# A gate's product with 16 moving columns in place of 128

**Profiler page.** How to read it: one execution, slowest core, us unless ns; L and a number is a source line. 1 busy time by engine, 2 the same in 40 slices (tenths; PEclk the granted TensorE clock), 3 DMA queues, 4 the chain that set the end, 5 groups by cost and what they waited for, 6 DMA issues and landing times. The chain is left out here.

```text
span 2190.9 us, 50340 instructions
## 1 busy us (share of the span) xinstructions
PE 1963.8 (90%) x17795; PEld 1651.8 (75%) x17795; DVE 1404.5 (64%) x3499; ACT 1151.8 (53%) x2049; POOL 649.1 (30%) x676
## 2 busy tenths in 40 slices
PE   4588998988998998999899897589999999999998
PEld 3466776776776776777777676478898998998997
DVE  6466776766776776777767665365666655666654
ACT  2254564555555555565555554355555545555543
POOL 3124334334334334334334331102112112112112
PEclk8699999999999999999899898689999999999999
DMA  9976756656656656656656644123322223322221
GB/s 268 254 211 192 192 153 190 192 147 181 180 175 185 190 160 185 192 160 189 194 150 189 195 132 137 41 81 100 120 78 94 84 79 101 106 79 93 82 80 35
DMA packets 205225, 320.12 MB, mean 146 GB/s; under 512 B 18502, under 2 KB 187071, under 8 KB 198928
## 3 DMA queue, kind: packets, MB, share of 16 engines
q1 hardware_dynamic: 192784, 286.32, 45.3%
q0 software_dynamic: 12288, 31.48, 4.6%
HBM read 201.04 MB, written 118.00 MB: 146 GB/s over the span
## 5 line engine op out<-in xcount | busy, mean ns | idle before, releaser
L625 DVE TENSOR_REDUCE M<-psS 128x4 f32<-128x512 f32 x512 | 349.4, 686 | 210.3 <-PE psS L1012 196.8
L539 ACT ACTIVATE PT<-psS,group_scale 128x512 f32<-128x512 f32 x512 | 343.4, 695 | 200.1 <-PE psS L995 197.3
L1192 POOL DMA_INDIRECT out_dram<-yo,ids x128 | 134.4, 1050 | 634.3 <-DVE yo L1310 603.5
L1227 ACT ACTIVATE hf<-psH,bias 128x512 f32<-128x512 f32 x256 | 176.2, 688 | 264.0 <-PE psH L94 227.7
L995 PE MATMUL psS<-Qs,Ks 99*128 99x128 bf16 x2048 | 215.9, 232 | 94.2 <-DMA Qs<-Mparts 85.1
L92 PE MATMUL psY<-w_high,h_high 128*128 128x256 f32 x1024 | 289.8, 283 | 0.0
L94 PE MATMUL psY<-w_low,h_high 128*128 128x256 f32 x1024 | 286.4, 280 | 0.0
L93 PE MATMUL psY<-w_high,h_low 128*128 128x256 f32 x1024 | 286.2, 279 | 0.0
L422 POOL TENSOR_TENSOR parts<-deep,parts 128x512 bf16<-128x512 f32 x128 | 147.9, 1157 | 442.6 <-ACT parts L468 442.6
L1252 DVE TENSOR_TENSOR h_low<-hf,h_high 128x512 fp32r<-128x512 f32 x256 | 177.5, 693 | 149.0 <-ACT h_high L1230 149.0
L995 PEld LDWEIGHTS psS<-Qs,Ks 99*128 99x128 bf16 x2048 | 149.8, 104 | 136.5 <-issue 78.4
(11 more groups left out here) (187 smaller groups left out, 4267.6 us busy)
## 6 DMA issues: line engine op xcount, KB each, us to landing
Qs<-qparts_dram SPq DMA_DIRECT2D x192, 256.0 KB
Ks<-kparts_dram SPq DMA_DIRECT2D x192, 256.0 KB
qparts_dram<-parts SPq DMA_DIRECT2D x64, 384.0 KB, 3.6
kparts_dram<-parts SPq DMA_DIRECT2D x64, 384.0 KB, 2.8
rows_dram<-empty_row SPq DMA_DIRECT2D x16, 1040.0 KB, 16.2
rows<-rows_dram SPq DMA_DIRECT2D x32, 520.0 KB, 3.7
wide<-in_x SPq DMA_DIRECT2D x32, 512.0 KB, 4.3
xr<-in_x SPq DMA_DIRECT2D x32, 512.0 KB, 4.3
```

The costliest lines, as they stand in the source:

```text
L539: nc.scalar.activation(PT[t % 2][:, 4 * k:4 * k + 4, :], psS2[k % 2][:], ACT.Exp, scale=group_scale[st.par(0)][:, t:t + 1]).then_inc(exp_d ...
L625: nc.vector.tensor_reduce(M[:, t, 4 * k:4 * k + 4], psS1[k % 2][:], AX_X, ALU.max).then_inc(max_done, 1)
L1227: nc.scalar.activation(hf[m % 2][:], psH[m % 4][:], ACT.Relu, bias=bias[p][:, m:m + 1]).then_inc(hf_kept, 1)
```

**Timings so far.**

| what | value |
|---|---|
| median of 3 runs | 2195.72 us |
| the profiled execution | 2192.69 us, span 2190.9 us, granted clock 0.935 |
| TensorE matmul busy | 1963.8 us, 90% |
| TensorE weight load busy | 1651.8 us, 75% |
| VectorE / ScalarE / GpSimd busy | 1404.5 / 1151.8 / 649.1 us |
| matmuls of the gate | 512, first at 154.9 us, last at 1410.1 us |
| matmul of the gate, min / median / max | 274 / 276 / 583 ns |

**Reference program.**

```python
x = x + xattn(layernorm(x), ctx_768, mask, Wq, Wk, Wv, Wo)     # x: 128 x 128 x 256
x = x + ffn(layernorm(x), Wg, bg, W1, b1, W2, b2)

def ffn(x, Wg, bg, W1, b1, W2, b2):                             # D 256, H 1024, E 16
    xf = x.reshape(-1, 256)
    score = softmax(xf @ Wg + bg, axis=-1)                      # 16384 x 16
    gate, idx = max(score, axis=-1), argmax(score, axis=-1)
    onehot = one_hot(idx, 16)
    pos = sum((cumsum(onehot, axis=0) - 1) * onehot, axis=-1)
    keep = pos < 1024
    buf = scatter of the kept rows of xf to (idx, pos)
    y = relu(buf @ W1 + b1) @ W2 + b2                           # by expert
    return where(keep, y[idx, pos] * gate, 0)
```

**Change tried.** The tile of the gate's weights is 16 columns wide instead of 128 and is no longer cleared first. The gate's matmul moves 16 columns and writes 16 columns of the result bank, at the same places as before. VectorE reads the same 16 columns of each 128.

```diff
-        wg = sb("wg", [P, DC, P])
+        wg = sb("wg", [P, DC, E])
...
                 dve.wait_ge(weights_loaded, 96)
-                nc.vector.memset(wg[:], 0.0)
...
-                chain.link(nc.vector.tensor_copy(wg[:, :, 0:E], lg[:, 0:DC, :]))
+                chain.link(nc.vector.tensor_copy(wg[:], lg[:, 0:DC, :]))
...
                 for b in range(G):
                     for c in range(DC):
-                        last = nc.tensor.matmul(psA[1][:, b * P:(b + 1) * P], x2T[:, c, b * P:(b + 1) * P], wg[:, c, :],
+                        last = nc.tensor.matmul(psA[1][:, b * P:b * P + E], x2T[:, c, b * P:(b + 1) * P], wg[:, c, :],
                                                 start=(c == 0), stop=(c == DC - 1))
                 last.then_inc(lg_done, 1)
```

**Outcome.** Run time went up by 0.63%.

The changed kernel takes 2210.78 us (median of 4 runs, 2206.13 to 2213.34) where the kernel before takes 2195.85 us (4 runs, 2191.90 to 2201.74). The ratio is 1.0063, with a 95% interval of 1.0035 to 1.0092: slower by 15 us.

The account below looks back on a forecast made before the run. TensorE's stream was taken to bound the attention stage, weight loads the gate: 0.2 to 0.26 us a step, 6 to 8 us in all, at most three quarters kept (4 to 6 us), giving 2190 us, between 2171 and 2199 us.

Parts of the forecast that it names:

- the sum for 2190 us: Attention stage: 6 to 8 us saved over 32 gates, of which three quarters at most stay, 4 to 6 us.
- a way to the slower side: TensorE's array nearly idle, or waiting longer, gets the lower clock more often: 10 to 15 us, near 2207 us; chance 0.10.
- the stage's boundary: End of the attention stage, about 1410 us: a longer TensorE wait there could bring the lower clock more often.
- The bound by the loads: Gate's matmuls: loading 128 f32 columns takes 105 to 112 ns, nearly a pair's 118 ns, so loads bound the stretch.
- The rival by which the loads need half of that: Gate: a pair falls to about 60 ns, the step wins 0.9 us, ending near 2168 us; no separate chance given.
- The size of the gain: Gate, each of 32 steps: 0.2 to 0.26 us saved, 6 to 8 us in all.
- the shorter last one: Last of the gate's 16 matmuls: moving fewer columns there saves about 0.1 us a step.
- The giving back by waits: Attention stage: an earlier TensorE waits longer for the transfer of the maxima's rows; three quarters at most of the gain stay.
- The small edits at the start: Kernel start: dropped memset and narrower copy, fractions of a microsecond on an idle start.

**Why the prediction was wrong.**

The forecast was 2190 us, a small gain, with a range of 2171 to 2199 us. The time is 2210.78 us, slower and outside the range. A gate is here the run of 16 matmuls that scores the experts, once in each of 32 steps.

**The main cause.** With 16 moving columns TensorE's lower clock, 1.2 GHz, is granted in or just behind a gate in 9 of 32 steps. With 128 columns that happens in none. Each such fall makes its step 1.80 us longer (42.84 us against 41.04 us), 16.2 us in all, while the shorter gates save 2.6 us. Moving 128 columns again with the small tile kept gives 2198.31 us, equal to the kernel before within the measurement. Moving 16 out of the old wide tile gives 2215.42 us. So it is the moved columns, not the tile. With 64 columns the gate is as short as with 16 (1.83 against 1.81 us) and the clock falls at no gate: 2199.45 us. With 16 columns in four groups of four matmuls, and other matmuls between them, it falls at two gates: 2201.49 us. These counts are each from one traced execution. The mean clock of all executions goes with them: 0.924 to 0.926 with the change, 0.915 to 0.928 with 16 columns out of the wide tile, 0.926 to 0.930 in four groups, 0.928 to 0.933 with 64 or 128 columns again.

**The step that failed** is the one that took the clock as unchanged: the sum for 2190 us has no term for it. In the traced execution the nine falls cost 16.2 us. The prediction named the array, nearly idle for 1.7 us at each gate (or a longer wait at the stage's boundary), as a way to the slower side that ends near 2207 us, and gave slower by over 0.5% a chance of 0.10. Its first half and its price were close to what was measured; the stage's boundary was not it, as the stretch from the last gate to the end grew by 0.8 us only. The chance was far too low. The trace of before held half a hint: from 150 to 1400 us the clock fell 30 times, about once a step. But each of these falls came behind idle time of TensorE, at least 2.09 us of the 4 us before it, and at the nine gates it was 0.14 us at most. So that trace showed a clock that is ready to fall, and no fall without idle time. What was new is that the change cut the moving columns to an eighth for 1.8 us of every step without making these 1.8 us noticeably shorter.

TensorE's busy time does not warn of it: in the microsecond in which the clock fell it reads 1.00, and it read 1.00 at the same place before. The Trainium skill, "TensorE: Matmul & The Clock Gate", in its section "What's actually happening", says that the share of its clock that TensorE is granted is set "based on how busy the PE has been recently". The runs agree in so far as the clock fell where the change had left TensorE less to move; the busy share of the profile, 1.00 with and without the fall, is not the number to read it from.

**The bound by the loads fits what was measured.** The prediction read from the durations of weight loads that loading 128 columns of f32 takes nearly as long as moving 128 columns, so that a pair would hardly get faster. A gate went from 1.89 to 1.81 us, 113 ns for each of 16, and its loads stayed at 1.86 us. The Trainium skill, "TensorE: Matmul & The Clock Gate", section "LDWEIGHTS (loading the stationary operand)", states that a load's duration goes by the columns of the stationary operand, 1.2 of them per ns; for 128 that is an estimate of 107 ns, and the 113 ns measured lie 6 ns above it. No run changed the loads, so that they set the pace is inferred from the pace alone, which hardly depends on the moving columns: 118 ns with 128, 115 ns with 64, 113 ns with 16. The rival by which the loads need half of that and the step wins 0.9 us did not occur.

**The size of the gain was too large.** It was put at 0.2 to 0.26 us a step and measures 0.08 us. The pace went from 118 to 113 ns. The forecast had added up 7 to 10 ns for each of 16 matmuls and 0.1 us for the shorter last one; what was measured is 5 ns for each, 0.08 us, and nothing for the last: from its start to that of the next matmul it is 0.11 us in both traces.

**The giving back by waits** was not where the time went. TensorE's wait for the transfer of the maxima's rows, from 400 to 1300 us, was 42.0 us after and 50.4 us before.

**The small edits at the start,** the memset left out and the narrower copy, were taken as worth nothing, and the runs show nothing of them: the small tile with 128 columns moved has a ratio of 1.0013 (0.9994 to 1.0031).

**What to carry to other kernels.**

Before moving columns are cut, look at what the matmul's pace is set by: where each one loads 128 f32 columns of its own, fewer moving columns make it hardly faster (118 to 113 ns here), and only leave the array with less to do. A run of such matmuls of 1.8 us was enough here to bring the lower clock in 9 of 32 steps, and in 13 with the wide tile. Keep the columns (64 were enough here), or scatter the thin matmuls among full ones, which took most of the loss away here, but not all (2201.49 us); and after any change compare the mean granted clock of both traces and the places where it falls, before engines and waits are compared.

**What was unexpected of the hardware.**

- Useless work was worth its time: 112 of 128 moved columns were zeros, and leaving them out cost 15 us. Repetitions of the 16 columns did as well as zeros (2198.31 us).
- The clock fell from 1.0 to 0.5 while TensorE had next to no idle time (0.13 us in the 4 us before), in the middle of 16 matmuls. Until then I had read such falls as the result of waits, such as the wait of 3.07 us for a transfer in which the clock fell at 682 us in the trace of before.
- The falls don't come at each gate, though all gates are alike: 9 of 32 in one trace, 13 in the one with the wide tile. The times spread widest with 16 columns out of the wide tile, 2202.73 to 2226.86 us over 8 runs, against 2193.90 to 2204.12 us over 10 runs with 64 columns; but the 4 runs of the changed kernel lie within 2206.13 to 2213.34 us. What picks the gates was not tried.
